# Expert FFN units: four expert numbers packed into one register load, and setup work moved between GpSimd and ScalarE

### Which function is being tuned?

```python
def ffn(xf):                      # 8192 tokens
    topk_scores, topk_idx = top_k(xf @ gate_W + gate_b, 2)
    weights = softmax(topk_scores)
    def expert(e):
        h = relu(_layernorm(xf @ W1[e] + b1[e], g1[e], be1[e]))
        return _layernorm(h @ W2[e] + b2[e], g2[e], be2[e])
    return sum(weights * expert(topk_idx)) + xf

x = x + 0.5 * ffn(_layernorm(x))
x = x + attention(_layernorm(x))          # causal softmax, then Wo
x = x + 0.5 * ffn(_layernorm(x))
```

### What does the change do?

The table holds one number a unit, the four expert numbers in base 4. Each engine loads it once and takes the four out by shift and mask. VectorE reads a unit ahead, and before the low half of the next unit's tokens (`turn_low`). The routing's end on VectorE, once per FFN, has two more small steps. ScalarE writes the constant key rows in units 10 to 17, GpSimd no longer; GpSimd splits the attention weights in four pieces, in units 4 to 7, in place of two operations.

```diff
 def experts(eng, k, s):
-    return [[eng.value_load(table[k][0:1, m, 2 * s + b:2 * s + b + 1], min_val=0, max_val=NEXP - 1)
-             for m in range(2)] for b in range(2)]
+    v = eng.value_load(table[k][0:1, s:s + 1], min_val=0, max_val=NEXP ** 4 - 1)
+    return [[eng.snap((v >> 2 * (2 * b + m)) & (NEXP - 1)) for m in range(2)] for b in range(2)]
...
 def before_attention(s):                        # GpSimd
-    if s == 4:
-        low_weights(wqkv, st_qkv, 3)
-    if s == 5:
-        low_weights(wo, st_wo, 4)
-    if s == 6:
-        eng.wait_ge(sem["pool_weights"], 4)
-    if 6 <= s < 14:
-        m, h = (s - 6) // 4, 4 * ((s - 6) % 4)
-        eng.memset(ks[m][:, h:h + 4, :], 1.0).then_inc(sem["keys_set"], 1)
+    if 4 <= s < 8:
+        a = (s - 4) * 512
+        w_, st = (wqkv, st_qkv) if s < 7 else (wo, st_wo)
+        high, low = [v[:, :, :].rearrange("p c n -> p (c n)") for v in w_]
+        a = a if s < 7 else 0
+        eng.wait_ge(sem["act_setup"], 3 if s < 7 else 4)
+        eng.tensor_tensor(low[:, a:a + 512], st[:, a:a + 512], high[:, a:a + 512].bitcast(fp32),
+                          ALU.subtract).then_inc(sem["pool_weights"], 1)
...
 for s in range(NU + 2):                         # ScalarE, FFN A
     ffn("A", s)
+    if 10 <= s < 18:
+        m, h = (s - 10) // 4, 4 * ((s - 10) % 4)
+        if s == 10:
+            eng.wait_ge(sem["pool_weights"], 6)
+        eng.activation(ks[m][:, h:h + 4, :].rearrange("p h (t s) -> p (h t) s", s=P),
+                       ones[:, :].unsqueeze(1).broadcast_to([P, 4 * T, P]), ACT.Copy).then_inc(sem["keys_set"], 1)
...
 def ffn(k, s):                                  # VectorE
...
+    if s == 0:
+        eng.wait_ge(sem[f"table_step_{k}"], at(f"table_step_{k}", 0))
+        held[n] = experts(eng, k, s)
+    if s + 1 < NU:
+        held[n + 1] = experts(eng, k, s + 1)
     if s + 1 < NU:
         turn_low(n + 1)
     if s < NU:
-        if s == 0:
-            eng.wait_ge(sem[f"table_step_{k}"], at(f"table_step_{k}", 0))
-        held[n] = experts(eng, k, s)
         eng.wait_ge(sem["y_rstd"], at("y_rstd", n))
```

More of the change, by code:

```diff
@@ L88, in macaron_kernel @@
         place = {k: [sb(f"place{k}{m}", [P, T], i32) for m in range(2)] for k in "AB"}
-        table = {k: sb(f"table{k}", [P, 2, NBLK], i32) for k in "AB"}
+        table = {k: sb(f"table{k}", [P, NU], i32) for k in "AB"}
         start = {k: sb(f"start{k}", [P, NBLK], i32) for k in "AB"}
@@ L235, in macaron_kernel @@
         NPOS = 4
-        NTABLE = 17
+        NTABLE = 18
         for k in "AB":
@@ L1159, in blocks @@
                     done(13 + 2 * m)
-                eng.tensor_copy(table[k][:, 0, :], rt_e[:, 0, :]).then_inc(sem[name], 1)
-                eng.tensor_scalar(table[k][:, 1, :], rt_e[:, 1, :], float(PAIRS[0][1]), None,
+                two = rt_e[:, 2, :].rearrange("p (s b) -> p s b", b=2)
+                eng.scalar_tensor_tensor(out=rt_e[:, 2, :], in0=rt_e[:, 1, :], scalar=float(NEXP), in1=rt_e[:, 0, :],
+                                         op0=ALU.mult, op1=ALU.add).then_inc(sem[name], 1)
+                done(16)
+                eng.scalar_tensor_tensor(out=rt_e[:, 0, 0:NU], in0=two[:, :, 1], scalar=float(NEXP ** 2), in1=two[:, :, 0],
+                                         op0=ALU.mult, op1=ALU.add).then_inc(sem[name], 1)
+                done(17)
+                eng.tensor_scalar(table[k][:, :], rt_e[:, 0, 0:NU], float(PAIRS[0][1] * (NEXP + NEXP ** 3)), None,
                                   ALU.add).then_inc(sem[name], 1)
```

### Where does the old version spend its time?

How to read it: one execution, slowest core, us unless ns; L and a number is a source line. 1 busy time by engine, 2 the same in 40 slices (tenths; PEclk the granted TensorE clock), 3 DMA queues, 4 the chain that set the end, 5 groups by cost and what they waited for, 6 DMA issues and landing times.

```text
span 2012.0 us, 44565 instructions
## 1 busy us (share of the span) xinstructions
PE 1623.8 (81%) x13288; PEld 1220.2 (61%) x13288; DVE 1300.5 (65%) x3477; ACT 1112.2 (55%) x2787; POOL 1146.2 (57%) x1798
## 2 busy tenths in 40 slices
PE   3354588899935989898999999999998729999994
PEld 3354587888833555555555555655554428888884
DVE  6755266777733766777677777777767336777774
ACT  2332255566622666666666666666665415666663
POOL 4766288877753434455444455444453335777776
PEclk9999999999967999999999999999999859999997
DMA  5231111111108766755656764756660120111110
GB/s 187 77 116 67 55 44 55 54 58 58 49 28 142 107 104 102 116 99 104 107 97 106 128 103 102 115 93 107 110 110 31 60 75 25 61 56 59 58 56 21
DMA packets 146497, 166.14 MB, mean 83 GB/s; under 512 B 16310, under 2 KB 136668, under 8 KB 146270
## 3 DMA queue, kind: packets, MB, share of 16 engines
q1 hardware_dynamic: 132046, 126.75, 32.9%
q0 software_dynamic: 13440, 35.72, 5.7%
q10 hardware_dynamic: 784, 0.81, 0.1%
HBM read 100.75 MB, written 63.25 MB: 82 GB/s over the span
## 4 chain that ended last, share of the span: by engine, by line
PE 55%; DVE 11%; issue 10%; POOL 9%; ACT 8%; DMA 4%; DVEq 2%; SPq 1%; POOLq 0%; ACTq 0%
PE bank L1367 18%; PE bank L1527 8%; PE bank L1511 6%; PE bank L1491 5%; PE bank L1555 4%; ACT space L904 4%; DVE bm L1266 3%; PE bank L1374 3%; PE bank L1359 2%; PE bank L1452 2%; PE bank L1493 2%; DVEq L402 1%; PE bank L1440 1%; POOL rs L710 1%; POOL sorted L595 1%
## 5 line engine op out<-in xcount | busy, mean ns | idle before, releaser
L1266 DVE TENSOR_REDUCE bm<-bank 128x4 f32<-128x512 f32 x640 | 435.3, 687 | 241.2 <-PE bank L1493 239.3
L904 ACT ACTIVATE space<-bank 128x512 f32<-128x512 f32 x640 | 369.8, 595 | 308.4 <-PE bank L1527 197.2
L746 POOL TENSOR_SCALAR_AFFINE_SELECT space<-space 128x256 f32<-128x256 f32 x512 | 199.7, 408 | 441.5 <-ACT space L904 440.7
L852 ACT ACTIVATE space<-bank 128x256 bf16<-128x256 f32 x560 | 207.2, 375 | 197.8 <-PE bank L1440 175.9
L1491 PE MATMUL bank<-ks,qsa 96*128 96x512 bf16 (+3 forms) x1024 | 277.2, 310 | 48.8 <-DVE bm L1266 30.5
L1511 PE MATMUL bank<-qsa,ks 99*128 99x512 bf16 (+3 forms) x1024 | 247.6, 303 | 57.6 <-ACT space L904 50.6
L1367 PE MATMUL bank<-w_h,xtO_l 128*128 x1120 | 252.2, 308 | 47.3 <-issue 25.9
L1367 PEld LDWEIGHTS bank<-w_h,xtO_l 128*128 128x128 f32 x1120 | 199.1, 196 | 61.7 <-issue 61.7
L1491 PEld LDWEIGHTS bank<-ks,qsa 96*128 96x128 bf16 x1024 | 100.7, 98 | 201.8 <-DVE bm L1266 120.5
L1226 DVE SCALAR_TENSOR_TENSOR space<-bank,rs,qsa 128x256 f32<-128x256 f32 x280 | 116.4, 477 | 156.5 <-issue 96.3
L1493 PE MATMUL bank<-mask_q,identb 128*128 128x128 bf16 x1024 | 195.8, 223 | 0.0
(11 more groups left out here) (252 smaller groups left out, 4422.0 us busy)
## 6 DMA issues: line engine op xcount, KB each, us to landing
scratch<-chunks SPq DMA_DIRECT2D x64, 384.0 KB, 2.5
qsa<-scratch SPq DMA_DIRECT2D x192, 128.0 KB, 4.7
ks<-scratch SPq DMA_DIRECT2D x192, 128.0 KB, 8.2
qsa<-sorted SPq DMA_DIRECT2D x140, 132.0 KB, 2.1
x<-out_dram SPq DMA_DIRECT2D x16, 512.0 KB, 5.4
res<-out_dram SPq DMA_DIRECT2D x16, 512.0 KB, 10.4
x<-in_L_attn_x_dram SPq DMA_DIRECT2D x6, 512.0 KB, 4.1
res<-in_L_attn_x_dram SPq DMA_DIRECT2D x5, 512.0 KB, 4.0
```

Source lines behind the costliest of these rows:

```text
L746: ins = eng.affine_select(out=v, in_=v, compare_op=ALU.is_ge, fill=0.0, base=0, pattern=[[0, 2], [1, P]], channel_multiplier=-1)
L852: ins = eng.activation(junk[:, (4 if done == "z" else 0) + 2 * b + m, :], halves(src(b))[:, m, :], ACT.Square, accum_out=dst[:, 2 * b + m: ...
L904: eng.activation(dst, v, ACT.Exp, scale=SCALE).then_inc(sem["exp_ready"], 1)
L1266: eng.tensor_reduce(dst, src, AX.X, ALU.max).then_inc(sem["block_maxima"], 1)
```

### How fast was the old version?

| what | value |
|---|---|
| median of three runs | 2007.51 us (2003.43 to 2016.69) |
| profiled execution | 2013.68 us, span 2012.0 us |
| busy over the span | PE 81%, DVE 65%, ACT 55%, POOL 57% |
| 280 to 360 us (FFN A, with setup) | PE 69.34, DVE 55.21, ACT 43.51, POOL 70.11 us busy of 80 |
| 440 to 550 us (FFN A, without) | PE 104.08, DVE 80.41, ACT 69.74, POOL 87.26 us busy of 110 |
| 1800 to 1880 us (FFN B) | PE 75.87, DVE 59.20, ACT 49.89, POOL 63.62 us busy of 80 |

### What was predicted before the run?

Reading expert numbers was taken to stall TensorE in FFN units of 9.27 us, with GpSimd's fill slowing eight units; 2007.5 less 31 for the reading and 8 for the fill gave about 1968 us, range 1936 to 2000.

### Faster or slower?

Run time went down by 0.93%.

The changed kernel takes 1992.74 us (median of 8 runs, 1981.58 to 1997.32) against 2010.22 us for the kernel before in the same comparisons (8 runs): a ratio of 0.9907, 95% interval 0.9879 to 0.9934, so 17.5 us faster. The two profiled executions lie 25.0 us apart (spans 2012.0 and 1987.0 us); 4 us of that fall in the attention, which the change doesn't touch and whose length moves by up to 12 us between the profiled executions of this study.

| profiled execution | first FFN, us | second FFN, us |
|---|---|---|
| before | 325.5 | 312.4 |
| after | 315.7 | 304.8 |

The account below looks back on a forecast made before the run.

Parts of the forecast that it names:

- the 1% that had been given 0.74: Whole kernel: faster by over 1% had chance 0.74, within 1% 0.21, slower by over 1% 0.05.
- Main cause of the measured gain: FFN units: TensorE's 0.52 us stall ahead of its first products comes from reading four expert numbers; one load is hidden.
- VectorE's expected 1.4 us less of reading a unit: FFN units, VectorE: its reading of expert numbers, about 2.9 us a unit, gets about 1.4 us shorter.
- The length of a read: TensorE's sequencer: load, two register operations and two asserts take some 0.63 us a read, 2.5 us a unit.
- The moved setup: First FFN: GpSimd's 1.84 us fill in eight units moves to ScalarE, saving about 1 us a unit, 8 us.
- the spreading of the weight split: First FFN, GpSimd: the weight split keeps its work and is only spread; no gain counted.
- I take 0.45 of the possible 0.75: 70 units, 31 us: Both FFNs: TensorE's shorter reading frees 0.5 us a unit, up to 0.25 more at the restart; 0.45 is counted.
- the 8.6 to 8.9 named: FFN units after the change: GpSimd's chain and VectorE stand near 8.6 to 8.9 us a unit.
- The feared way to no gain: VectorE's separate shifts and masks need as long as before, holding back the low half: near 2000 us, or 2015.

Follow-up runs that it names:

- Packing alone: The changed kernel with the setup work put back on GpSimd, so only the packed reading is new; 2000.86 us against 2013.46.
- setup alone: The kernel before with key rows filled by ScalarE and the weight split in four pieces, its reading unchanged; 2005.65 us against 2013.46.

### Why was the prediction right in direction and wrong in size?

The forecast was 1968 us, 39 us saved; 17.5 us were saved (1992.74 us, ratio 0.9907, 95% interval 0.9879 to 0.9934). That is inside the stated range of 1936 to 2000 us, but under the 1% that had been given 0.74.

- **Main cause of the measured gain: right.** The forecast said that TensorE's sequencer stalled each unit while it read four expert numbers, and that one load would be hidden behind queued matmuls. Packing alone, with the setup left on GpSimd, took 2000.86 us against 2013.46 for the kernel before, and shortened the second FFN from 312.4 to 304.4 us (the first was 2.9 us longer in that execution). It was TensorE's reading that counted: with VectorE back at four separate reads the kernel still took 1989.95 us, against 2010.62 for the kernel before. VectorE's expected 1.4 us less of reading a unit was no gain on the path.
- **The length of a read: right by luck.** The forecast summed a load, two register operations and two asserts to 0.63 us a read, 2.5 us a unit. The trace shows one operation and one assert a read, 0.46 us together with the load; but the four reads of a unit begin 0.64 to 0.65 us apart (1804.31 to 1806.25 us in one unit of the kernel before), so the 2.5 us hold, with gaps in place of the operations that are not there.
- **The moved setup: right.** Eight units with the key fill took 10.6 us because GpSimd paced them; 8 us were forecast for the move to ScalarE. The setup alone measured 2005.65 us against 2013.46, 7.8 us less; in its profiled execution the first FFN was 8.7 us shorter and the second unchanged. ScalarE's fill, 1.91 us each, found its room. Not all of it is the fill's: the spreading of the weight split, put at nothing in the forecast, shortened the unit that had held the larger piece from 11.84 to 9.67 us.
- **The step that failed: "I take 0.45 of the possible 0.75: 70 units, 31 us".** The forecast of the new floor was good: undisturbed units went from 9.2 to 9.5 us down to 8.74, inside the 8.6 to 8.9 named. What it missed is that the new floor is two limits at once with nothing to spare. One is GpSimd's serial work of 8.74 us a unit. The other is a ring through memory: base on ScalarE, its squares, variance and factor on GpSimd, scatter, landing, next base. Followed in one unit it takes 2.63 us from base to variance (1803.21 to 1805.84), 3.63 to the second scatter (to 1809.47) and 2.44 to the next base (to 1811.91): 8.70 us. Any landing later than usual lengthens its unit, and nothing wins that back. In the second FFN nine units of 34 took 9.8 to 10.7 us, 10.5 us over 8.74 together; the second FFN fell by 7.6 us, 0.22 a unit in place of 0.45. Over the whole kernel the term of 31 us measured 12.6 us with the packing alone, and about 10 on top of the moved setup (17.5 less 7.8).
- **Shown by the third buffer.** With a third buffer for the unit's sum, so that a base waits for the scatter of three units earlier, the changed kernel took 1972.13 us against 2013.46 (ratio to before 0.9821, 0.9774 to 0.9869): the second FFN fell from 304.8 to 294.5 us, the first from 315.7 to 303.2. The same buffer in the kernel before moved nothing (ratio 1.0002, 0.9983 to 1.0022). So the missing half of the forecast gain was lost to this wait, and it cost time only once the change had brought the unit down to the ring's length.
- **In the first FFN the loss was larger.** Setup alone brought it from 325.5 to 316.8 us; the packing on top of that only to 315.7. Eleven units there were long, some 16 us over 8.74 together, and four with a piece of the weight split took 10.1 us each, GpSimd's 8.74 and the 1.3 us of the piece.
- **The two limits are separate.** With one of GpSimd's adds left out, two successive units still took 8.65 and 8.72 us and GpSimd idled 1.44 us of each: the ring holds by itself. With the third buffer a unit took 8.74 us and GpSimd waited for no other engine in it: GpSimd holds by itself.
- **The feared way to no gain did not come.** It was that each shift and each mask is an operation of its own, as long as those of a read. Each is one, seven a unit on either engine, but of some 0.03 us on TensorE and 0.045 on VectorE, not 0.15 and 0.19. VectorE's earlier reading ahead of the low half did not hold back TensorE's products: the stall ahead of them by issue left TensorE's list of waits.

Why a landing is late at times is read from the changed kernel's DMA packets, and no run tested it. In the second FFN ten scatters landed 3.2 to 3.8 us after their issue, nine of them in the nine long units and one behind the last unit. A scatter's data packets otherwise begin 1.5 to 2.0 us after its issue. Between 1665 and 1950 us there were 26 instruction packets of 16 KB on DMA queue q8, of 0.9 to 1.4 us each. Ten of them ran across such a stretch, and just those ten scatters were late, their last two data packets beginning only as the instruction packet ended: in one, the other data packets had begun by 1801.60 us, the instruction packet ran from 1800.84 to 1802.03, and the last two began at 1802.02 and 1802.51. The other 16 lay outside such a stretch, beside units of 8.7 us too, and no scatter there was late. So a late scatter's data seem to wait behind an instruction packet; the records name no DMA engine of a packet, and no run took the packets away.

### What carries over to other kernels?

Before adding up a stall's length over all iterations, follow the loops that cross iterations, through memory too, and compare their lengths with the iteration that will be left: here a ring of 8.7 us lay under units of 9.3, and showed only as a wait of about 1 us a unit. A floor that is only just reached by a ring with a DMA in it is reached only in undisturbed iterations, so a stall removed there wants one more buffer at the same time (17.5 us became 41 with it). Which of two engines' identical waits counts is told by a run that shortens only one of them.

### What did the runs show of the hardware that had not been expected?

In the changed kernel a scatter of 128 rows landed 2.5 us after its issue as a rule and between 2.3 and 3.8 us in 1780 to 1900 us, with DMA engines 20% busy; about 1.0 us of that is the issuing instruction itself. The spread above 2.5 us is what cost the time here. The Trainium skill's page "DMA: Bandwidth & Descriptors", section "Anatomy of one DMA — SWDGE (gpsimd) path", puts about 2.0 us of a transfer down to fixed costs, mostly waiting for the receipt of the last byte. The 2.3 us at the least is near that.

GpSimd leaves about 0.54 and 0.30 us ahead of the two scatters of a unit, which the trace puts down to issue. With the third buffer, where it waited for no other engine, its operations in a unit of 8.74 us add up to 7.44 us, the two gaps are 0.85, and the other 0.45 lie in short gaps between operations; between 1700 and 1900 us it was busy for 167.35 us of 200. Its busy share therefore does not show that it is full.
